# The source product of layer one as three float32r products of high and low parts, in a two-layer graph network on one core

## The edit

The copy of the transposed source rows becomes a float32r high part, still written by ACT. A new DVE operation, placed in DVE's order between the residual addition and the carry, writes the low part: PSUM minus the high part, 128x512. TensorE makes three float32r products in place of the float32 one, in the order high x root high, high x root low, low x root high, and waits for the low part ahead of the third. The low and high parts of `root1` exist already. Nothing else is changed.

```diff
-        hTe = sb("hTe", [P, 2, K, P])
+        hTe_hi, hTe_lo = sb("hTe_hi", [P, 2, K, P], F32R), sb("hTe_lo", [P, 2, K, P], F32R)
+        hTe_low_ready = sem("hTe_low_ready")
...
+                def hTe_low_part(e):
+
+                    waits(dve, "dve", (hTe_ready, e + 1), (eP_done, e))
+                    V.tensor_tensor(hTe_lo[:, :, :, :].rearrange("f u k p -> f (u k p)"), P1[0][:, :],
+                                    hTe_hi[:, :, :, :].bitcast(F32).rearrange("f u k p -> f (u k p)"),
+                                    op=ALU.subtract).then_inc(hTe_low_ready, 1)
...
                         V.tensor_tensor(x_g, psum[2][:, :], x_g, op=ALU.add).then_inc(res_ready, 1)
+                    if layer == 1:
+                        hTe_low_part(e)
                     if known(g) and g == PAIRS:
                         carry(PAIRS - 1, PAIRS - 1, 1)
...
-                        A(hTe[:, :, :, :].rearrange("f u k p -> f (u k p)"), P1[0][:, :], ACT.Copy).then_inc(hTe_ready, 1)
+                        A(hTe_hi[:, :, :, :].rearrange("f u k p -> f (u k p)"), P1[0][:, :], ACT.Copy).then_inc(hTe_ready, 1)
...
                         waits(pe, "pe", (hTe_ready, e + 1))
-                        for u in range(2):
-                            for k in range(K):
-                                last = mm(P1[1][:, u * D:(u + 1) * D], hTe[:, u, k, :], root1_sb[:, k, :],
-                                          start=False, stop=(k == K - 1), skip_group_check=True)
+                        for part, (a, w) in enumerate(((hTe_hi, root1_hi), (hTe_hi, root1_lo), (hTe_lo, root1_hi))):
+                            if part == 2:
+
+                                waits(pe, "pe", (hTe_low_ready, e + 1))
+                            for u in range(2):
+                                for k in range(K):
+                                    last = mm(P1[1][:, u * D:(u + 1) * D], a[:, u, k, :], w[:, k, :],
+                                              start=False, stop=(part == 2 and k == K - 1), skip_group_check=True)
                         last.then_inc(eP_done, 1)
```

## What the kernel has to compute

```python
h = relu(layernorm(x))                        # x: [100000, 256] float32
def rgcn_layer(x, src, dst, edge_type, W, root, bias):   # 25000 edges, 16 types
    out = x @ root + bias                     # root: [256, 256]
    for r in range(16):
        # mean over the edges of type r that end in a node
        s = segment_sum(x[src] * mask_r, dst); cnt = segment_sum(mask_r, dst)
        # W[r]: 64 diagonal blocks of 4 x 4
        out = out + block_diagonal(s / maximum(cnt, 1), W[r])
    return out
x = x + rgcn_layer(relu(rgcn_layer(h, ..., W1, root1, bias1)), ..., W2, root2, bias2)
```

## Baseline

| | |
|---|---|
| time, median of 3 runs | 3044.44 us (3043.97 to 3047.14) |
| the profiled execution's own time | 3044.13 us |
| its span in the profile | 3042.4 us |
| busy over the span | PE 87%, PE weight loads 68%, DVE 74%, ACT 55%, POOL 72% |
| busy in the stretch 600 to 1100 us (layer one) | PE 493.67 us of 500, DVE 391.53, ACT 325.17, POOL 319.33 |
| granted TensorE clock in that stretch | 1.00 of full speed |

### Profiler output for the unedited kernel

The page is one execution under the profiler, slowest core; times in us unless marked ns, Lnnn a source line. Parts: engine busy times, 40 slices in busy tenths (PEclk is TensorE's granted clock), DMA queues, the critical chain, the costliest instruction groups (busy, mean ns, idle before and its releaser), DMA issues. The chain is left out here.

```text
span 3042.4 us, 68061 instructions
## 1 busy us (share of the span) xinstructions
PE 2661.7 (87%) x15844; PEld 2058.5 (68%) x16089; DVE 2262.7 (74%) x3605; ACT 1683.1 (55%) x3431; POOL 2203.1 (72%) x2209
## 2 busy tenths in 40 slices
PE   0199999999999999997999999989998968888886
PEld 0177777777777777775666666666666648888886
DVE  6677777777777777775888788878887856666665
ACT  0166666666666666664555555545555536666664
POOL 7366666666666666665888888888888868888886
PEclk9999999999999999998999999999999979999999
DMA  0344444444444444444666566655555545555553
GB/s 20 101 147 150 148 148 148 148 152 151 148 149 150 151 151 151 151 145 130 175 172 176 167 172 172 172 167 170 171 169 171 171 126 185 186 188 186 188 186 129
DMA packets 333159, 474.54 MB, mean 156 GB/s; under 512 B 72742, under 2 KB 263569, under 8 KB 332714
## 3 DMA queue, kind: packets, MB, share of 16 engines
q1 hardware_dynamic: 264114, 374.12, 37.0%
q0 software_dynamic: 68992, 99.82, 13.6%
HBM read 265.45 MB, written 209.94 MB: 156 GB/s over the span
## 5 line engine op out<-in xcount | busy, mean ns | idle before, releaser
L715 POOL TENSOR_TENSOR half<-prod 128x512 f32<-128x512 f32 x392 | 503.7, 1285 | 299.3 <-DVE prod L814 274.7
L814 DVE TENSOR_TENSOR prod<-banks,h_scaled 128x1024 f32<-128x1024 f32 x392 | 477.6, 1218 | 258.1 <-PE banks L1045 171.5
L912 ACT ACTIVATE hn<-x_sb,nnmr,nrstd 128x256 f32<-128x256 f32 x784 | 406.7, 598 | 0.8 <-DVE nnmr L801 0.8
L939 ACT ACTIVATE sums<-banks 128x256 f32<-128x256 f32 x392 | 148.7, 379 | 397.7 <-DVE msg L823 389.8
L718 POOL TENSOR_TENSOR msg<-half 128x256 f32<-128x256 f32 x392 | 287.6, 734 | 98.3 <-POOL half L715 95.1
L748 POOL DMA_INDIRECT h1in<-sum,idx_sum x196 | 305.7, 1560 | 54.4 <-issue 49.3
L1064 PE MATMUL banks<-msg,same_dst 128*128 128x256 f32 x784 | 255.3, 407 | 82.9 <-DVE same_dst L831 72.7
L846 DVE SCALAR_TENSOR_TENSOR o1T_lo<-banks,o1T_hi 128x1024 fp32r<-128x1024 f32 x196 | 240.0, 1224 | 96.5 <-ACT o1T_hi L931 96.5
L1025 PE MATMUL banks<-hT_hi,root_hi 128*128 128x512 f32 x784 | 284.0, 443 | 1.1 <-DVE hT_lo L838 1.1
L786 DVE BATCH_NORM_STATS2 nbn<-x_sb 128x6 f32<-128x512 f32 x392 | 259.9, 704 | 19.4 <-DMA x_sb<-in_x 13.5
L724 POOL DMA_INDIRECT xe<-in_x,ecol x196 | 192.0, 979 | 102.3 <-issue 61.5
(11 more groups left out here) (172 smaller groups left out, 6186.4 us busy)
## 6 DMA issues: line engine op xcount, KB each, us to landing
x_sb<-in_x SPq DMA_DIRECT2D x196, 512.0 KB
out<-x_sb SPq DMA_DIRECT2D x196, 512.0 KB
sum<-sums SPq DMA_DIRECT2D x196, 256.0 KB
p_src<-psrc_out SPq DMA_DIRECT2D x98, 256.0 KB
h1in<-p_src SPq DMA_DIRECT2D x98, 256.0 KB
s1d<-sum SPq DMA_DIRECT2D x98, 256.0 KB, 2.9
s2d<-sum SPq DMA_DIRECT2D x98, 256.0 KB
etab<-edge_table SPq DMA_DIRECT2D x196, 32.0 KB
```

The lines of the kernel that those rows point to most:

```text
L715: G.tensor_tensor(half[:, :], prod[:, u, 0:2 * D], prod[:, u, 2 * D:4 * D], op=ALU.add).then_inc(half_ready, 1)
L814: V.tensor_tensor(prod[:, u, :].rearrange("p (i b o) -> p i b o", o=DB, i=DB), psum[3][:, :].rearrange("p (i b o) -> p i b o", o=DB, i=DB) ...
L912: last = A(hn[:, q, :], x_sb[:, r % 4, q, :], ACT.Relu, scale=nrstd[:, q:q + 1], bias=nnmr[:, q:q + 1])
```

## Timing with the edit

Change in run time: -0.79%.

The changed kernel takes 3021.78 us (median of 4 runs, 3018.91 to 3023.43) beside 3045.52 us for the kernel before in the same series (3043.97 to 3047.14): a ratio of 0.9921, 95% interval 0.9904 to 0.9938. That is 23.7 us less, where 44 us were forecast.

What follows compares the result with a forecast made beforehand. The prediction took TensorE to set layer one's pace: 0.45 us less a step over 98 steps makes 44 us, with at most 0.1 us a step lost to two narrow waits. It forecast 3002 us, range 2994 to 3022.

Steps and rivals of the forecast that it cites:

- 44 us: Layer one: 0.45 us less in each of 98 steps; layer two and the third loop keep their time.
- at most 10 of them lost: Layer one: nearly all of the saving stays, with at most 0.1 us a step lost to two narrow waits.
- Who sets the pace: Layer one, 600 to 1100 us: TensorE busy 493.67 of 500 us, DVE 391.53, ACT 325.17; source product on TensorE's path.
- The size of the new product: Source product on TensorE: twelve float32r matmuls at 0.12 us each take 1.45 us, in place of 1.90 us.
- the forecast saving of 0.45 us a step: Source product, layer one: 1.45 us instead of 1.90 us makes each step 0.45 us shorter.
- Room on DVE: The new DVE operation, 0.6 to 0.65 us, must fit; 1.66 us idle lies ahead of the next pair's product.
- margins of 0.1 to 0.2 us for the low part: Low part stands at about 708.5 us; TensorE wants it after eight matmuls, at 708.65.
- the narrow waits: TensorE's waits for DVE's low part and masks (about 709.4, wanted at 709.66): at most 0.1 us a step lost.

## Afterwards

### Why the prediction was half right

The main cause of the 23.7 us gained is the shorter source product on TensorE, which sets the pace of layer one: it takes 1.60 us instead of 1.90. Over 98 steps this is 29 us, and 0.29 us are what the steps behind the loop save (12.50 before, 12.21 after). Small losses around the loop's turns take part of it back. The measured 3021.8 us lie 0.2 us inside the upper end of the predicted range, 3022. That is luck: the prediction's own terms, 44 us saved and at most 10 of them lost, reach to 3010, and its wide range had no further term behind it. The Trainium skill, page "FP8 and Floating Point Precision", section "TensorE Precision Notes", says that a true float32 product takes four passes. The trace agrees roughly: a float32 product of 256 columns costs 0.475 us (1.90 for four, with the edges of the group in it), a float32r one 0.12.

**Who sets the pace.** The prediction said TensorE, with DVE and ACT behind it. Right: with the low part left out and eight matmuls the kernel took 2968.2 us, 48.7 us less than with twelve and the low part left out too, and 98 x 4 x 0.12 us are 47.

**The size of the new product.** Here the sum failed: the forecast saving of 0.45 us a step was too large by half. The prediction took 1.90 us for the old product and 12 x 0.12 = 1.45 us for the new one. The 1.90 us run to the start of the next group and hold the edges of the product; the 0.12 us come from the middle of another group and hold none. Measured, eight matmuls take 1.12 us and twelve 1.60, which is 0.12 us each and 0.16 us of edges: about 0.07 at the first matmuls and 0.09 behind the last. Twelve cost 1.60 us, so the saving was 0.30 us a step and not 0.45. This takes 98 x 0.15 = 15 us of the 20 that are missing. The Trainium skill, page "TensorE: Matmul & The Clock Gate", section "Back-to-back issue gap", gives 262 cycles for an isolated matmul of 256 columns at full clock, which is 0.109 us, and says that in a stream weight load and matmul together set the spacing; the rows show 0.12 us. No run tells what makes the edges.

**Room on DVE.** The prediction estimated 0.60 to 0.65 us for the new operation and margins of 0.1 to 0.2 us for the low part. Its record lasts 0.69 us, a little more, though it adds only 0.64 us to DVE's busy time; the low part stood 0.30 us before its matmul, the masks 0.51 us. So DVE fits, as said, and its work costs no visible time: with DVE's operation kept and only TensorE's wait for it taken out, the kernel took 3014.2 us; with both gone, 3016.9 us, the same within the interval.

**What the prediction did not see.** It allowed up to 0.1 us a step for the narrow waits. The wait for the low part is met in time in every row read here, and still costs 0.24 us where the loop turns back: there the next step's first matmul comes 1.13 us after the low part is done, behind only four matmuls. The step with the turn saves 0.17 us (12.60 to 12.43) while the others save 0.25 to 0.30. It takes both, the wait and the way back. In the last round, which has the same wait and does not go back, the step takes 12.22 us and nothing is lost behind the product. Without the wait the turn step takes 12.21 to 12.26 us, with or without DVE's operation; with the wait met 0.27 us earlier it takes 12.25; with the slow float32 product there it takes 12.57 with nothing lost right behind the product. The turn is not quite free in the kernel before either: there its step takes 12.60 us, and 12.51 in the last round. Against four steps outside the loop (4 x 12.50 before, 4 x 12.21 after) a round takes 0.21 us more before and 0.37 after, so the change adds 22 x 0.16 = 3.5 us. I read it so, and no run shows the mechanism itself: TensorE's instructions are not brought forward past a wait that is open, so the work of turning back, which is otherwise done while matmuls run, starts late. That reading fits all the kernels.

The rest of the 20 us, about 2 us, is not settled. Nor is it why the kernel with DVE's operation and without the wait gained also in the other steps (3014.2 us in all, 12.21 to 12.25 us a step).

### What to carry to other kernels

Price both sides of an exchange between the same two marks. If the old group is measured up to the start of the next one, the new one needs its edges too; here a group costs 0.16 us plus 0.12 us a matmul. A wait that is met in time is not free next to a loop's branch: count what stands between the last wait and the branch. Making a loop body longer to save turns can cost far more than the turns: eight steps a round instead of four made this kernel 42.8 us slower.

### What the runs showed of the hardware

- With the loop of layer one made of eight steps instead of four, each turn cost 4.8 us more, and one instruction queue carried 0.71 MB instead of 0.26. The first matmuls behind TensorE's stall of 2.88 us came at half their pace (0.99 and 0.85 us for two, instead of 0.66 and 0.47), at a granted clock of 0.50, the 1.2 GHz level. By the packets, the longer body is loaded again at each turn. The Trainium skill, page "Advanced Engine Details and Errata", section "ISA Cache", says that TensorE holds 128 KB of instructions and the other engines 32 KB; the runs agree that there is a limit between the two lengths. They do not measure how large the body is on each engine, but the longest stall without a wait is on ACT, 3.40 us, and TensorE waits for ACT behind it.
- At the loop's turn TensorE's next matmul came 1.13 us after the last wait inside the step was met, 0.24 us later than its pace; without the way back, in the last round, it came after 0.89 us. With the wait met 0.27 us earlier nothing was lost right behind the product. The whole step still took 0.05 to 0.09 us longer at a turn than in the last round, in that kernel (12.25 and 12.20) and in the kernel before (12.60 and 12.51).
- A record that is missing looks like a wait: "0.24 <-ACT hTe_hi" stands where a matmul of 0.39 us ran. The distance between its neighbours, 0.52 us in both kernels, shows it.
